# The second mixture's weights requested during time mixing, and its four stages put in one block

## What was changed

During time mixing SyncE also requests the second mixture's gate, biases and expert weights. The raw weights land in the buffers of the low parts. The plane tiles of time mixing become a ring of four sequences, whose requests wait for the sequence four earlier to be added. The row of biases `b2` is split there too, on VectorE at the third sequence's statistics.

The second mixture then has one block: `second_router`, `rank_phase`, `expert_phase` and `planes_phase` follow each other on every engine with semaphores between them. Its high parts are made on ScalarE and its low parts in place on VectorE, twelve parts of 128 x 1024 elements; the last three low parts stand behind the ranking. The turned tokens alternate between two PSUM banks, the logits of all tokens gather in one bank, and the normalised tokens of all sequences have a place of their own.

```diff
+def second_router(nc, m, v, k, ctx, block):
+    ...
+    AT_ONCE = 1024
+    FIRST_NORMS, LATER_PARTS = 5, 3
+    def take_low(dve, n):
+        hi, lo = parts[n]
+        dve.wait_ge(k.hi_done, n + 1)
+        dve.tensor_tensor(lo, f32(lo), f32(hi), ALU.subtract).then_inc(k.lo_done, 1)
+    ...
+    @block.tensor
+        def turn(b):
+            pe.wait_ge(xn_ready, b + 1)
+            at_least(pe, xt_ready, b - 1)
+            ...                                    # 4 transposes into bank b % 2
+        def gates(b):
+            pe.wait_ge(xt_ready, b + 1)
+            ...                                    # 4 products of 128 x 8 into bank 2
+        turn(0)
+        for b in range(B):
+            if b + 1 < B:
+                turn(b + 1)
+            gates(b)
+    @block.scalar
+        act.preload_act_table(ACT.Exp)
+        for b in range(B):
+            act.wait_ge(xt_in, b + 1)
+            at_least(act, logits_in, b - 1)
+            act.activation(xt[:, b % 2].rearrange("p k t -> p (k t)"), m.banks[:, b % 2, :], ACT.Copy).then_inc(xt_ready, 1)
+            take_high(b)
+        for n in range(B, len(parts)):
+            take_high(n)
+    @block.vector
+        for b in range(FIRST_NORMS):
+            norm(b)
+        for n in range(len(parts) - LATER_PARTS):
+            take_low(dve, n)
+            if n + FIRST_NORMS < B:
+                norm(n + FIRST_NORMS)
+        dve.wait_ge(logits_in, B)
+        dve.tensor_tensor(k.logits[:], m.banks[:, 2, 0:NT * E].rearrange("p (t e) -> p e t", e=E),
+                          k.gate_b[:].unsqueeze(2).broadcast_to([P, E, NT]), ALU.add).then_inc(logits_ready, 1)
...
 def expert_phase(nc, m, v, k, ctx, block, A, r):
+        if not r:                                  # GpSimd, before the first gather
+            pool.wait_ge(*k.rows_known)
+            pool.wait_ge(k.stored, k.all_stored)
...
+        if not r:                                  # VectorE, before the first tile
+            for n in k.later_parts:
+                k.take_low(dve, n)
...
-def rwkv_phase(nc, m, r, k, ctx, block):
+def rwkv_phase(nc, m, r, k, ctx, block, A, v, later):
-    y = sb("y", [P, 2, NT, D])
+    y = sb("y", [P, 2, YB * S, D])                 # YB = 4
...
         for b in range(B):
+            at_least(sp, done["added"], b + 1 - YB)
             for c in range(2):
                 plane = k.y_dram[c * TOK + S * P * b:c * TOK + S * P * (b + 1)]
-                sp.dma_start(y[:, c, S * b:S * b + S, :], plane.rearrange("(s p) d -> p s d", p=P)).then_inc(here[c][b], 16)
+                sp.dma_start(y[:, c, y_at(b), :], plane.rearrange("(s p) d -> p s d", p=P)).then_inc(here[c][b], 16)
+            if b == YB - 1:
+                sp.dma_start(flat_stage, wide("b2", 2)).then_inc(bias_here, 16)
+                ...                                # gate and gate bias
+            elif b == YB:
+                sp.dma_start(later.b1[:], wide("b1", P)).then_inc(later_here, 16)
+            elif b == YB + 1:
+                for hb in range(v.hb):
+                    sp.dma_start(f32(w2_lo[hb][:]), e_first("w2T", hb)).then_inc(later_here, 16)
+            elif b > YB + 1:
+                kb = b - YB - 2
+                sp.dma_start(f32(w13_lo[kb][:]), e_first("w13T", kb)).then_inc(later_here, 16)
...
+                if b == 2:
+                    self.split_bias()              # VectorE, at the end of stats(2)
...
+        pool.memset(f32(later.b2[:]), 0.0).then_inc(bias_zero, 1)
...
+def second_layer(nc, m, v, k, out):
+    with phase(nc) as scope:
+        k.weights[0] = weight_part(nc, v, "hi", scope, "left")
+        block = scope.enter_context(nc.Block())
+        with ExitStack() as front:
+            second_router(nc, m, v, k, front, block)
+            rank_phase(nc, m, v, k, front, block)
+        with ExitStack() as buffers:
+            expert_phase(nc, m, v, k, buffers, block, None, None)
+            planes_phase(nc, m, v, k, out, buffers, block)
```

More of the change, by code:

```diff
@@ L713, in __init__, with mixture_memory @@
         self.hb = hidden // P
-def mixture_memory(nc, v, ctx):
+def mixture_memory(nc, v, ctx, side):
     k = Names()
-    sb = lambda name, shape, dt=F32: ctx.enter_context(nc.sbuf_tensor(f"{v.tag}_{name}", shape, dt))
+    sb = lambda name, shape, dt=F32: ctx.enter_context(nc.sbuf_tensor(f"{v.tag}_{name}", shape, dt, side=side))
     k.logits = sb("logits", [P, v.experts, NT])
@@ L726, in mixture_memory @@
         k.b1, k.b2 = sb("b1", [P, v.experts, 2 * v.hidden]), sb("b2", [P, v.experts, D], F32R)
+        k.gate, k.gate_b = sb("gate", [P, KB, v.experts]), sb("gate_b", [P, v.experts])
     k.xn_dram = nc.dram_tensor(f"{v.tag}_xn", [TOK + 1, D], F32).ap()
@@ L729, in mixture_memory, with weight_part @@
     return k
[L732 to L736, removed]
+def weight_part(nc, v, part, ctx, side):
+    sb = lambda name, shape: ctx.enter_context(nc.sbuf_tensor(f"{v.tag}_{name}", shape, F32R, side=side))
+    return ([sb(f"w13_{part}{kb}", [P, v.experts, 2 * v.hidden]) for kb in range(KB)],
+            [sb(f"w2_{part}{hb}", [P, v.experts, D]) for hb in range(v.hb)])
 def router_phase(nc, m, A, v, k, ctx):
@@ L748, in router_phase @@
     gate = sb("gate", [P, KB, E])
-    gate_b = sb("gate_b", [P, E])
     w_shapes = ((KB, 2 * v.hidden), (v.hb, D))
@@ L757, in router_phase @@
         th, s1, h = (sb(n, [P, 2, HSB * S * P]) for n in ("th", "s1", "h"))
-    if v.lin_bias:
-        bias_stage2 = sb("bias2", [2, E, D])
     (small_here, shared_here, xn_ready, stored0, stored1, xt_in_psum, xt_ready, lg_in_psum, lg_done, up_done,
-     th_done, s1_done, h_done, down_done, added, bias_done) = (
+     th_done, s1_done, h_done, down_done, added) = (
         sem(n) for n in
         "small_here shared_here xn_ready stored0 stored1 xt_in_psum xt_ready lg_in_psum lg_done up_done "
-        "th_done s1_done h_done down_done added bias_done".split())
+        "th_done s1_done h_done down_done added".split())
     stage_here, w_hi_done, w_lo_done = ({key: sem(f"{n}{key[0]}{key[1]}") for key in stages}
@@ L768, in router_phase @@
     stored = (stored0, stored1)
-    if not v.shared:
-        up_done = lg_in_psum
-    bias_zero, spare_zero, spare_stored, b1_here = (sem(n) for n in ("bias_zero", "spare_zero", "spare_stored", "b1_here"))
+    spare_zero, spare_stored = sem("spare_zero"), sem("spare_stored")
     spare = sb("spare", [1, D])
     w_dram = (A["w13T"].rearrange("e (k p) n -> p e k n", p=P), A["w2T"].rearrange("e (k p) n -> p e k n", p=P))
-    w_parts = (k.w13, k.w2)
+    w_parts = tuple(zip(*k.weights))
     expert_at = lambda c, half: bass.ds(half if 2 * E == B else c, 1)
@@ L813, in router_phase @@
     block = ctx.enter_context(nc.Block())
-    small = 16 * (1 + 2 * bool(v.lin_bias))
     @block.sync
@@ L818, in _ @@
         sp.dma_start(gate[:], A["gateT"].rearrange("(k p) n -> p k n", p=P)).then_inc(small_here, 16)
[L819 to L825, removed]
+        sp.dma_start(s13[:], A["s13T"].rearrange("(k p) n -> p k n", p=P)).then_inc(shared_here, 16)
+        sp.dma_start(s2[:], A["s2T"].rearrange("(k p) n -> p k n", p=P)).then_inc(shared_here, 16)
         class Sp(Work):
@@ L844, in _ @@
         schedule(sp, Sp())
-        if v.lin_bias:
-            sp.dma_start(k.b1[:], A["b1"].rearrange("(o e) n -> o e n", o=1).broadcast_to([P, E, 2 * v.hidden])).then_inc(b1_here, 16)
-            sp.wait_ge(b1_here, 16)
         for z in range(2):
@@ L856, in _ @@
         pool.memset(spare[:], 0.0).then_inc(spare_zero, 1)
-        if v.lin_bias:
-            pool.memset(f32(k.b2[:]), 0.0).then_inc(bias_zero, 1)
     @block.tensor
@@ L898, in down @@
                 last.then_inc(down_done, 1)
-        pe.wait_ge(small_here, small)
-        if v.shared:
-            pe.wait_ge(shared_here, 32)
+        pe.wait_ge(small_here, 16)
+        pe.wait_ge(shared_here, 32)
         schedule(pe, PE())
@@ L945, in products @@
                 lg = m.banks[:, 1, 0:S * E].rearrange("p (s e) -> p e s", s=S)
[L946 to L950, removed]
+                dve.tensor_copy(out, lg).then_inc(lg_done, 1)
                 if v.shared:
@@ L972, in weights @@
                     last.then_inc(w_lo_done[kind, z], 1)
[L974 to L982, removed]
@@ L983, in _, with take_high, norm @@
-        schedule(dve, Dve())
-def rank_phase(nc, m, v, k, ctx):
+        schedule(dve, Dve())
+def second_router(nc, m, v, k, ctx, block):
+    E = v.experts
+    sb = lambda name, shape, dt=F32: ctx.enter_context(nc.sbuf_tensor(f"{v.tag}r_{name}", shape, dt))
+    sem = lambda name: nc.alloc_semaphore(f"{v.tag}r_{name}")
+    xn, xt, spare = sb("xn", [P, NT, D]), sb("xt", [P, 2, KB, S * P]), sb("spare", [1, D])
+    xn_ready, xt_in, xt_ready, logits_in, logits_ready, spare_zero = (
+        sem(n) for n in "xn_ready xt_in xt_ready logits_in logits_ready spare_zero".split())
+    k.stored, k.hi_done, k.lo_done = (sem(n) for n in "stored hi_done lo_done".split())
+    k.all_stored = 16 * (B + 1)
```

(146 more changed lines are left out.)

## The program it belongs to

```
x = x + attention(layernorm(x))
x = x + mixture_1(layernorm(x))        # 4 experts, hidden 512, two chosen per token, one shared expert
x = x + time_mixing(layernorm(x))      # RWKV: three projections, a recurrence over the tokens, output projection
x = x + mixture_2(layernorm(x))        # 8 experts, hidden 256, two chosen per token

def mixture_2(x):
    logits = x @ gate_w.T + gate_b
    top_vals, top_idx = top_k(logits, 2)
    routing = softmax(top_vals)
    for e in range(8):
        h = x @ w1[e].T + b1[e]
        y = h[:, 0::2] * sigmoid(1.702 * h[:, 0::2]) * (h[:, 1::2] + 1.0)
        out += (y @ w2[e].T + b2[e]) * weight_of(e)
```

## The kernel as it stood

| what | us |
| --- | --- |
| median time of three runs | 838.3 |
| the profiled execution's own time | 843.94 |
| its span in the profile | 842.1 |
| last instruction of time mixing ends | 612.78 |
| first instruction of the second router | 614.16 |
| first instruction of the second ranking on VectorE | 659.37 |
| last instruction of the ranking ends | 680.46 |
| first gather of the second mixture's experts | 682.12 |
| first plane of the second mixture read back | 820.83 |

### Profiler output for the unedited kernel

One profiled execution on the slowest core, in us unless ns is written; L12 is line 12 of the kernel. 1 busy time (PEld: TensorE's weight loads), 2 busy tenths in 40 slices (PEclk: granted clock), 3 DMA queues, 4 the chain that ended last, 5 costly groups with the idle time before them and its releaser, 6 DMA issues. The chain is left out here.

```text
span 842.1 us, 14068 instructions
## 1 busy us (share of the span) xinstructions
PE 658.5 (78%) x4281; PEld 539.2 (64%) x4281; DVE 543.8 (65%) x1133; ACT 343.9 (41%) x761; POOL 340.5 (40%) x320
## 2 busy tenths in 40 slices
PE   4889999669916999999966899999536048889870
PEld 3556665358815888888855688888435037767760
DVE  4578989617683465454422789998656657666656
ACT  1567777323402333333324655544135014333340
POOL 6887864000005334343124566653310045665530
PEclk9799999959966999999996999999755559999995
DMA  4000000045303111111015000000049112222219
GB/s 126 1 2 2 2 1 2 4 151 170 118 0 112 50 54 57 58 51 57 26 58 175 1 1 1 0 1 1 1 146 292 63 57 69 82 83 77 69 58 299
DMA packets 37408, 54.22 MB, mean 64 GB/s; under 512 B 6868, under 2 KB 29142, under 8 KB 37206
## 3 DMA queue, kind: packets, MB, share of 16 engines
q1 hardware_dynamic: 28056, 31.79, 11.8%
q0 software_dynamic: 7104, 19.41, 7.3%
q10 hardware_dynamic: 2176, 2.10, 0.8%
HBM read 37.28 MB, written 15.99 MB: 63 GB/s over the span
## 5 line engine op out<-in xcount | busy, mean ns | idle before, releaser
L1594 PE MATMUL banks<-r_xt,r_w_mixed 128*128 128x256 f32 x384 | 87.0, 387 | 1.4 <-ACT r_xt L1662 1.4
L1594 PEld LDWEIGHTS banks<-r_xt,r_w_mixed 128*128 128x128 f32 x384 | 73.5, 193 | 12.6 <-ACT r_xt L1662 2.1
L1330 DVE SCALAR_TENSOR_TENSOR f0x_s<-f0x_th,banks 128x512 f32<-128x512 f32 x35 | 24.0, 687 | 83.1 <-ACT f0x_th L1292 67.3
L1206 POOL DMA_INDIRECT f_y<-f0x_yout,f_slot_of x35 | 34.4, 984 | 98.6 <-ACT f0x_yout L1308 98.6
L1206 POOL DMA_INDIRECT f_y<-f1x_yout,f_slot_of x39 | 38.9, 997 | 47.8 <-ACT f1x_yout L1308 43.0
L560 DVE TENSOR_REDUCE a_ssum<-a_e 128x6 f32<-128x1536 f32 x32 | 55.9, 1748 | 2.7 <-ACT a_e L446 2.7
L1292 ACT ACTIVATE f0x_th<-banks 128x512 f32<-128x512 f32 x35 | 20.9, 598 | 86.9 <-PE banks L1248 86.9
L1248 PE MATMUL banks<-f_w_hi,f0x_xt_hi 128*128 x140 | 56.2, 401 | 0.2 <-issue 0.2
L1248 PE MATMUL banks<-f_w_hi,f0x_xt_lo 128*128 x140 | 55.8, 399 | 0.0
L1248 PE MATMUL banks<-f_w_lo,f0x_xt_hi 128*128 x140 | 55.5, 396 | 0.0
L1190 POOL DMA_INDIRECT f1x_xg<-f_xn,f_token_of x39 | 38.9, 997 | 34.2 <-POOLq L1879 22.6
(11 more groups left out here) (337 smaller groups left out, 1909.8 us busy)
## 6 DMA issues: line engine op xcount, KB each, us to landing
f0r_stage<-in_f_w13T SPq DMA_DIRECT2D x4, 1024.0 KB
r_y<-f_y SPq DMA_DIRECT2D x16, 256.0 KB, 5.2
f1r_stage<-in_f_w13T SPq DMA_DIRECT2D x8, 512.0 KB
f0r_stage<-in_f_w2T SPq DMA_DIRECT2D x4, 512.0 KB
f_xn<-f0r_xn SPq DMA_DIRECT2D x8, 256.0 KB, 5.3
f1r_stage<-in_f_w2T SPq DMA_DIRECT2D x8, 256.0 KB
f_xn<-f1r_xn SPq DMA_DIRECT2D x8, 256.0 KB, 3.9
f_b<-in_f_b SPq DMA_DIRECT2D x1, 2048.0 KB, 9.8
```

Of the source, the lines that this page charges most:

```text
L1206: pool.indirect_dma_start(k.y_dram, bass.IndirectOffsetOnAxis(ap=k.slot_of[:, done:done + 1], axis=0), yout[:, done % YB, :], None).then_i ...
L1330: dve.scalar_tensor_tensor(out=s1[:, t % 2, :], in0=th[:, t % 2, :], scalar=1.0, in1=glu_part, op0=ALU.add, op1=ALU.mult).then_inc(s1_done, 1)
L1594: last = pe.matmul(bank(1 + kind)[:, eb * T:(eb + 1) * T], r.w_mixed[:, kind, j // KB, j % KB, eb * P:(eb + 1) * P], xt[:, b % 2, j % KB, ...
```

## A guess before measuring

The old router was taken as bound by its weight stream, what is left by TensorE at half clock. Savings of 23.4 and 1.3 us, less 0.5 in time mixing, were taken as 24: 814.3 us, range 808 to 820.

## Timing with the edit

Run time went down by 2.7%.

The median of four runs is 815.36 us (814.38 to 817.15) against 837.54 us (836.65 to 841.12) before: a ratio of 0.9731, 95% interval 0.9706 to 0.9757, so 22.2 us are gone. The profiled execution took 816.16 us, its span is 814.5 us.

A forecast was written before the change was run, and what follows sets the result against it.

The forecast's parts named there:

- TensorE bounds what is left of the router, at half clock: Second router: transposes and gate products repeat every 2.53 us, eight take 20.2; ranking at about 636 instead of 659.4, saving 23.4 us.
- The branch with a risen clock, 810 us: Second router: if TensorE's clock rises, VectorE and ScalarE set the end near 631.5; total about 810 us; no chance given.
- The old router is bound by its weight stream: Second router before the change: its 44.80 us keep the DMA engines 72% busy at 235 GB/s.
- A semaphore instead of the barrier brings the first gather 1.3 us closer: Between ranking and first gather: a semaphore leaves some 0.4 us between last result (680.46) and gather (682.12), saving 1.3 us.
- Three subtractions of the weight split, put behind the ranking, an estimated 3.9 us, fit into the wait for the first gathered tile: Behind the ranking, on VectorE: the three late subtractions, 3.9 us, fit into the wait, with experts and planes unchanged.
- Time mixing pays 0.5 us: Time mixing: the 3.56 us bias split falls into VectorE's idle 4.05 us, ring requests come early; 0.5 us added.
- the slow branch: Time mixing: plane requests queue behind 8.4 MB of weights and biases, 36 us; if all stalled, about 850 us; no chance given.

## Review

### Why the prediction was right, and where it missed

The main cause: the second router shrank from 45.21 to 22.16 us, and that is more than the whole gain of 22.2 us. The prediction said 814.3 us, the kernel takes 815.36. The closeness is in part luck: the prediction's saving of 24 us was 1.8 too large, and 0.76 of that is made up by the time before, which came out at 837.54 us with a fourth run instead of the 838.3 that it was taken from.

- *TensorE bounds what is left of the router, at half clock.* Right, but for the last 0.7 us, in which the logits' addition stood behind subtractions on VectorE. The prediction took a turn, one sequence's transposes and gate products, as 2.53 us from the old trace and the router as about 21.8 us; the turn takes 2.46, the router 22.16. With half of the gate products left out the router took 17.05 us. The granted clock stayed at 0.50 although TensorE was busy for 20.10 of 22.15 us on transposes and products of 8 columns. The branch with a risen clock, 810 us, didn't happen.
- *The old router is bound by its weight stream.* This reason was wrong, though the sum did not hang on it: it took the old router's length from the trace and worked out the new one from TensorE. With the weights and the bias b1 requested at the start of the changed router instead of during time mixing, but as whole tiles, the router took 26.51 us: requesting them early is worth 4.35 us, and 3.99 of these are one wait for the first tile. The old 235 GB/s and 72% of busy DMA engines were the form, not a limit: the same weights came at 359 GB/s. Four shares could be told. Requests by expert, two under way, each waiting for the low part of an earlier one, with the parts made in smaller pieces, cost 7.1 us (33.65 against 26.51, by a run). The split of the bias b2 ahead of the first normalisation cost 5.4 (27.54 against 22.16, by a run), and 1.6 more in the old trace, where its request took longer. The late request cost 4.35 (by a run). The end, where VectorE waited 4.64 us for the late bias b1, a store behind it and the barrier instead of 0.26, cost 4.4 (read from the two traces alone, not tried by a run). That makes 22.9 of 23.05 us, if the shares add up as they stand; no run undid all of them together.
- *A semaphore instead of the barrier brings the first gather 1.3 us closer.* Right for the gather, 0.28 us behind the ranking's last result instead of 1.66.
- *Three subtractions of the weight split, put behind the ranking, an estimated 3.9 us, fit into the wait for the first gathered tile.* This is the step that failed. VectorE did have that time, but the gathers are issued on GpSimd in the same time, and they took 2.12 and 1.86 us instead of 1.06 and 0.95. The first expert product came 7.36 us behind the ranking instead of 6.76: the 1.3 us saved turned into 0.6 lost. With the subtractions moved into the router the gathers took 1.06 and 0.96 us and the product came 5.44 us behind. The router was then 3.41 us longer, so by the two traces the late place is still 1.5 us the better one, at a price that the prediction put at nothing.
- *Time mixing pays 0.5 us.* It paid nothing that the trace shows (173.55 us against 173.70): the bias split lay in VectorE's idle time, and the plane tiles of the ring came early enough. So the slow branch, in which the plane requests queue behind the weights and the time is 850 us, didn't happen either.

The sum predicted -23.4, -1.3 and +0.5, which make 24.2 and were taken as 24; measured are -23.05, +0.60 and -0.15.

### What to carry to other kernels

DMA engines that are busy 72% of a stage needn't be its limit, and here not even busy ones throughout were: with the weights requested whole in the router, TensorE still set the pace behind one wait. See whether each request waits for the computation on an earlier one, and compare its rate with that of whole requests elsewhere. What remains when a stream is moved away is read from the engine that repeats without gaps, at the clock it had. Before work is put into an engine's idle time, look at what the other engines issue in that time, GpSimd's gathers above all.

### What the runs showed of the hardware that was not expected

GpSimd's indirect gather takes longer beside VectorE's subtraction of two SBUF operands. Beside subtractions of 128 x 1024, 1.22 us each, the first gather took 2.12 us; beside those of 128 x 512, about 0.5 us each (3.84 for eight), in the kernel that requests and splits the weights expert by expert, it took 1.56; without subtractions 1.06. It took 2.12 us in all four kernels that have the three pieces of 128 x 1024 there. The added 1.06 and 0.50 us are near the length of one subtraction, not that of the row of them (3.50 and 3.84 us). The subtractions show no such loss: a piece of 128 x 1024 takes 1.22 us beside the gathers as in the router.

```profile
667.54 3.84 DVE L982 TENSOR_TENSOR f_w_lo<-f_w_lo,f_w_hi 128x512 fp32r<-128x512 f32 x8 [0.21 <-DVE f_slot_of L1221]
667.61 1.56 POOL L1282 DMA_INDIRECT f1x_xg<-f_xn,f_token_of  x1 [54.42 <-DVE f_slot_of L1221]
669.48 1.46 POOL L1282 DMA_INDIRECT f1x_xg<-f_xn,f_token_of  x1 [0.31 <-issue]
```

The Trainium skill, page "SBUF — State Buffer", section "Who interferes with whom", states that a VectorE instruction with two SBUF inputs contends with a GpSimd instruction that reads SBUF. These gathers, which take their row numbers from SBUF, agree: 2.12 us with the subtractions, 1.06 without. That it is the reading of the row numbers that collides was not tried by a run.
